# Attention and bilinear warp on one core: x1 statistics in the attention, border queries, and split window stores

**Profile.** One profiled execution on the slowest core, in us unless ns is written; L12 is line 12 of the kernel. 1 busy time (PEld: TensorE's weight loads), 2 busy tenths in 40 slices (PEclk: granted clock), 3 DMA queues, 4 the chain that ended last, 5 costly groups with the idle time before them and its releaser, 6 DMA issues.

```text
span 15112.2 us, 299363 instructions
## 1 busy us (share of the span) xinstructions
PE 12988.5 (86%) x89128; PEld 11148.0 (74%) x89128; DVE 11716.2 (78%) x28402; ACT 10190.9 (67%) x16139; POOL 6290.2 (42%) x6527
## 2 busy tenths in 40 slices
PE   6999856999999999999599995779549999999998
PEld 5888756777777777777488884767437777777777
DVE  7777754888888888888877777568548888888888
ACT  3666501888888888888466662148548888888888
POOL 0000000566666666666300000036666666666666
PEclk9999955999999999999799996579779999999999
DMA  3111265222222222222311114632112222222222
GB/s 118 40 40 40 72 183 146 55 57 56 58 56 57 56 57 56 56 56 55 115 39 40 40 40 151 168 90 56 38 27 56 57 57 56 56 56 57 56 56 48
DMA packets 2188014, 1010.08 MB, mean 67 GB/s; under 512 B 1337680, under 2 KB 2160976, under 8 KB 2177744
## 3 DMA queue, kind: packets, MB, share of 16 engines
q1 hardware_dynamic: 1843408, 885.60, 21.0%
q0 software_dynamic: 203264, 51.59, 4.4%
q10 hardware_dynamic: 139264, 50.36, 1.3%
HBM read 716.19 MB, written 270.81 MB: 65 GB/s over the span
## 4 chain that ended last, share of the span: by engine, by line
PE 49%; DVE 24%; issue 14%; DMA 4%; POOL 3%; SPq 2%; ACT 2%; DVEq 1%; POOLq 0%; ACTq 0%
PE banks L1469 16%; DVE warped L1199 9%; PE banks L1302 6%; PE banks L1456 5%; DVE space L1211 4%; PE banks L1365 3%; PE banks L1314 3%; PE banks L1333 3%; PE banks L1356 3%; PE banks L1297 3%; PE bank L1399 2%; SPq L596 2%; PE bank L1420 2%; DMA space<-x_scratch 2%; DMA neighbour_table<-entries 1%
## 5 line engine op out<-in xcount | busy, mean ns | idle before, releaser
L778 POOL DMA_INDIRECT near<-neighbour_table,idx x6144 | 6041.4, 983 | 8703.5 <-issue 7000.3
L1469 PEld LDWEIGHTS banks<-space 128*128 128x128 f32 x53248 | 6720.1, 199 | 815.7 <-ACT space L1644 220.3
L1469 PE MATMUL banks<-space 128*128 128x80 f32 x53248 | 6670.5, 281 | 113.3 <-DMA space<-window_table 84.2
L1635 ACT ACTIVATE space<-banks,cell 128x1024 f32<-128x1024 f32 x3328 | 3700.0, 1112 | 1258.6 <-PE banks L1456 1114.5
L1211 DVE TENSOR_TENSOR space<-banks,space 128x640 f32<-128x640 f32 x3328 | 2729.6, 820 | 1586.1 <-PE banks L1469 1565.0
L1644 ACT ACTIVATE space<-space 128x1024 f32<-128x1024 f32 x3328 | 3494.1, 1050 | 0.0
L1199 DVE TENSOR_REDUCE warped<-space 128x32 f32<-128x640 f32 x3328 | 2690.0, 808 | 0.0
L1456 PE MATMUL banks<-parts_of,selector 128*128 128x512 bf16 x6656 | 2115.7, 401 | 297.5 <-issue 189.9
L1456 PEld LDWEIGHTS banks<-parts_of,selector 128*128 128x128 bf16 x6656 | 633.3, 112 | 777.7 <-issue 594.1
L1553 ACT ACTIVATE space<-space,nmax 128x160 f32<-128x160 f32 x2048 | 857.6, 421 | 400.9 <-DVE nmax L915 374.5
L1376 PE MATMUL banks<-wv,space 128*128 128x128 f32 x2048 | 792.7, 491 | 278.6 <-DVE entries L992 268.0
(11 more groups left out here) (190 smaller groups left out, 14598.5 us busy)
## 6 DMA issues: line engine op xcount, KB each, us to landing
space<-window_table SPq DMA_DIRECT2D x3328, 96.0 KB
near<-neighbour_table,idx POOLq DMA_INDIRECT x6144
window_table<-space SPq DMA_DIRECT2D x40, 1664.0 KB, 14.5
space<-in_x SPq DMA_DIRECT2D x32, 2048.0 KB, 7.5
space<-in_x SPq DMA_DIRECT2D x256, 256.0 KB, 2.7
x_scratch<-space SPq DMA_DIRECT2D x256, 256.0 KB, 2.1
space<-x_scratch SPq DMA_DIRECT2D x32, 2048.0 KB, 7.4
space<-x_scratch SPq DMA_DIRECT2D x128, 512.0 KB, 3.5
```

Source lines behind the costliest of these rows:

```text
L778: pool.indirect_dma_start(near[:, k, u, h, :], None, tables[b], bass.IndirectOffsetOnAxis(idx[:, k, u, h:h + 1], 0)).then_inc(gathered[b][ ...
L1469: ins = nc.tensor.matmul(dst[:, u // 2, at:at + QR * CI], hats[:, j, u * P:(u + 1) * P], win_v[:, par, 2 * i + j, row:row + QR * CI], star ...
L1635: nc.scalar.activation(hats_of(par, k, i).rearrange("p j i -> p (j i)"), pair_bank[0][:, :, :].rearrange("p j i -> p (j i)"), ACT.Abs, bia ...
```

**Timings so far.**

| what | value |
|---|---|
| time, median of 3 runs | 15062.82 us (15059.26 to 15063.45) |
| the profiled execution's own time | 15113.96 us |
| its span in the profile | 15112.2 us |
| attention, 280 to 1450 us (1170 us) | PE busy 1164.9, DVE 841.9, ACT 716.8 us; granted clock 1.00; DMA share 0.13 |
| statistics of x1, 1850 to 1950 us (100 us) | PE 0, DVE 89.5 us; DMA share 0.75 and 0.80 in its two halves |
| table, 2400 to 2500 us (100 us) | PE busy 86.6, DVE 56.7, ACT 13.3 us; granted clock 0.50; DMA share 0.61 |
| warp, 2850 to 2900 us (50 us) | PE busy 47.2, DVE 44.0, ACT 42.9, POOL 32.9 us; granted clock 0.93 |

**Reference program.**

```python
def _L0_conv_ref(x, w_in, b_in, w_out, b_out, band):      # B, T, F, C = 2, 128, 256, 256; band = 16
    qkv = x.reshape(B * T, F, C) @ w_in.T + b_in
    q, k, v = (heads(t) for t in jnp.split(qkv, 3, axis=-1))
    scores = jnp.einsum('bhid,bhjd->bhij', q, k) / jnp.sqrt(D)
    keep = jnp.abs(i - j) <= band
    attn = jax.nn.softmax(jnp.where(keep, scores, -jnp.inf), axis=-1)
    out = jnp.einsum('bhij,bhjd->bhid', attn, v).transpose(0, 2, 1, 3).reshape(B * T, F, C)
    return (out @ w_out.T + b_out).reshape(B, T, F, C)

def _L1_conv_ref(u, w_f1, b_f1, w_f2, b_f2, w_v, b_v):
    flow = _conv1x1(jax.nn.relu(_conv1x1(u, w_f1, b_f1)), w_f2, b_f2)
    value = _conv1x1(u, w_v, b_v)
    return _periodic_bilinear(value by head, base grid + flow by head)

def _gn(v, G=32, eps=1e-5):       # mean and variance over all rows and positions, for 32 groups of 8 channels
    ...

x = x + _L0_conv_ref(_gn(x), ...)
x = x + _L1_conv_ref(_gn(x), ...)
```

**Change tried.**

- x1_out, the tile of attention's results, becomes a view of rows_in, the tile of the statistics: two halves of eight rows. A row's result is written into its half; once a half is full, its 32 group statistics are taken on VectorE during the next eight steps, four a step. The reading back of x1 for its statistics is gone. The attention loop has 16 steps a turn.
- The transposed probabilities are P + P + 2 x 32 queries a head instead of 2 x 256: each half of the keys meets the 128 queries of its own half by a transpose, and the 32 border queries of the other half by a matmul with 32 columns of the identity. The multiplication with v has four matmuls a head over 128, 32, 128 and 32 queries, instead of two over 256. The copies out of PSUM are 320 instead of 512 wide.
- The window rows of a group are stored in pieces of 13 heads, spread over the chunks of the next group, each issued behind a load of x1 rows.

```diff
--- before.py
+++ after.py
@@ -41,6 +41,7 @@
     SCALE = float(D) ** -0.5
     WIN = P + 2 * BAND
     WLO = [0, F - WIN]
+    EDGE = WIN - P
     MASKED = -1e30
     GROUPS, EPS = 32, 1e-5
     GS = C // GROUPS
@@ -56,6 +57,8 @@
     ROWS = T * F // P
     SR = 16
     SCH = ROWS // SR
+    RH = SR * P // F
+    GROUP_ROWS = 2 * RH
 
     TR = 4
     TCH = H // TR
@@ -184,10 +187,10 @@
         rsum = sb("rsum", [P, HEADS, 2])
         PSTEP = F + WLO[1]
         prob = sb("prob", [P, HEADS, 2 * PSTEP])
-        pt = att_space([P, HEADS, 2, F])
+        pt = att_space([P, HEADS, F + 2 * EDGE])
         att_t = att_space([P, NC_, F])
         x_bo = att_space([P, 2, NF, C])
-        x1_out = att_space([P, 2, NF, C])
+        x1_out = rows_in.rearrange("p h (t q) c -> p h t q c", q=NF)
 
 
         t_in = rows_space([P, 2, TR, W])
@@ -367,7 +370,8 @@
         AGAIN = -(-YT // VR)
         PEEL = AGAIN + AGAIN % 2
         AGAINS = [-(-AGAIN // 2), AGAIN // 2]
-        N_VSTORES = [3 * (H // VR // 2) + 3 * n for n in AGAINS]
+        VSETS = 6
+        N_VSTORES = [VSETS * (H // VR // 2) + VSETS * n for n in AGAINS]
 
 
         ATT_LINKS, TABLE_LINKS, PREP_LINKS, STATS_LINKS = 8, 2, 21, (9, 5)
@@ -430,14 +434,15 @@
                 stats_end(2 * b)
                 att_loads(b)
                 front(b, 0, 0)
-                step(b, 0, 0), step(b, 0, 1)
-                with eng.Fori(1, T // 2 - 2) as i:
-                    step(b, i, 0), step(b, i, 1)
-                step(b, T // 2 - 2, 0), step(b, T // 2 - 2, 1)
-                step(b, T // 2 - 1, 0), step(b, T // 2 - 1, 1, last=True)
-                stats_body(2 * b + 1, 0)
-                with eng.Fori(1, SCH // 2) as i:
-                    stats_body(2 * b + 1, i)
+
+                def rows_of(i):
+                    for r in range(GROUP_ROWS):
+                        step(b, i, r, last=isinstance(i, int) and GROUP_ROWS * i + r == T - 1)
+
+                rows_of(0)
+                with eng.Fori(1, T // GROUP_ROWS - 1) as i:
+                    rows_of(i)
+                rows_of(T // GROUP_ROWS - 1)
                 stats_end(2 * b + 1)
                 table_begin(b)
 
@@ -516,10 +521,6 @@
 
             def stats_body(s, i):
                 src = stats_source(s)
-                if s % 2 and isinstance(i, int) and i == 0:
-
-                    for k in range(2):
-                        sp.wait_ge(x1_stored[k], 16 * (T // 2) * (s // 2 + 1))
                 for k in range(2):
 
                     wait(sp, rows_read, s * SCH + 2 * i + k - 1)
@@ -544,18 +545,20 @@
             def front(b, pair, k):
                 load_next(b, 2, 0)
 
-            def store_x1(b, t, k):
+            def store_x1(b, i, r):
+
+                t, h = GROUP_ROWS * i + r, r // RH % 2
                 sp.wait_ge(x1_ready, b * T + t + 1)
-                sp.dma_start(x1[b, t].rearrange("(q p) c -> p q c", p=P), x1_out[:, k]).then_inc(x1_stored[k], 16)
-
-            def step(b, pair, k, last=False):
-                t = 2 * pair + k
+                sp.dma_start(x1[b, t].rearrange("(q p) c -> p q c", p=P), x1_out[:, h, r % RH]).then_inc(x1_stored[h], 16)
+
+            def step(b, i, r, last=False):
+                t = GROUP_ROWS * i + r
                 if not (isinstance(t, int) and t == 0):
-                    store_x1(b, t - 1, 1 - k)
+                    store_x1(b, i, r - 1)
                 if not (isinstance(t, int) and t + 3 >= T):
-                    load_next(b, t + 3, 1 - k)
+                    load_next(b, t + 3, (r + 1) % 2)
                 if last:
-                    store_x1(b, t, k)
+                    store_x1(b, i, r)
 
             def load_t(b, c, k):
                 sp.dma_start(t_in[:, k], x1[b, :, ds(c * TR, TR), :]).then_inc(t_loaded[k], 16)
@@ -580,21 +583,25 @@
 
                     sp.wait_ge(t_u_ready, b * TCH + c + 1)
                     load_t(b, c + 2, k)
-                if j == JG - 1 and k:
-
-                    store_windows(b, group, par)
-
-            def store_windows(b, group, par):
-
-                sp.wait_ge(vrows_ready, (b * (H // VR) + group + 1) * VR)
-                for x0, q, np_ in ((0, 0, P), (P, 1, P), (W, 0, XW)):
-                    for below in (0, H):
-                        if below and not (isinstance(group, int) and group * VR < YT):
-                            continue
-                        rows = min(VR, YT - group * VR) if below else VR
-                        dst = windows[b].rearrange("h x y -> x h y")[x0:x0 + np_, :, ds((group * VR + below) * CI, rows * CI)]
-                        sp.dma_start(dst, vrows[0:np_, par, q].rearrange("p h y c -> p h (y c)")[:, :, 0:rows * CI]
-                                     ).then_inc(vrows_stored[par], 16)
+                if not (isinstance(group, int) and group == 0):
+                    store_windows(b, group - 1, 1 - par, 2 * j + k, 2 * JG)
+
+            def store_windows(b, group, par, turn, turns):
+
+                again = isinstance(group, int) and group * VR < YT
+                pieces = [(below, x0, q, np_, h0) for below in ((0, H) if again else (0,))
+                          for x0, q, np_ in ((0, 0, P), (P, 1, P), (W, 0, XW)) for h0 in (0, WW // 2)]
+                if turn == 0:
+                    sp.wait_ge(vrows_ready, (b * (H // VR) + group + 1) * VR)
+                for below, x0, q, np_, h0 in pieces[turn::turns]:
+                    rows = min(VR, YT - group * VR) if below else VR
+                    dst = windows[b].rearrange("h x y -> x h y")[x0:x0 + np_, h0:h0 + WW // 2,
+                                                                 ds((group * VR + below) * CI, rows * CI)]
+                    src = vrows[0:np_, par, q].rearrange("p h y c -> p h (y c)")[:, h0:h0 + WW // 2, 0:rows * CI]
+                    sp.dma_start(dst, src).then_inc(vrows_stored[par], 16)
+
+            def table_end(b):
+                store_windows(b, NGR - 1, 1, 0, 1)
 
             def load_w(b, pair, par, k):
                 ty, tx = tile_at(pair, k)
@@ -654,7 +661,7 @@
                 pass
 
             schedule(sp, stats_body, nothing, front, step, att_loads, table_begin, table_chunk,
-                     nothing, warp_begin, warp_unit, warp_end)
+                     table_end, warp_begin, warp_unit, warp_end)
 
             for k in range(2):
                 sp.wait_ge(y_stored[k], 16 * (UNITS // 2) * B)
@@ -816,7 +823,7 @@
 
             def stats_body(s, i):
                 for k in range(2):
-                    dve.wait_ge(rows_loaded[k], 16 * (s * (SCH // 2) + i + 1))
+                    dve.wait_ge(rows_loaded[k], 16 * (s // 2 * (SCH // 2) + i + 1))
                     for g in range(GROUPS):
                         last = dve.bn_stats(bn[:, 2 * i + k, g, :], rows_in[:, k, :, g * GS:(g + 1) * GS])
                     last.then_inc(rows_read, 1)
@@ -870,31 +877,46 @@
                                   bv_in[:, :].unsqueeze(1).to_broadcast([P, NF, C]), ALU.add
                                   ).then_inc(v_ready, 1)
 
-            def add_out_bias(b, t, pair, k):
-
-                dve.wait_ge(x_loaded[k], 16 * (b * (T // 2) + pair + 1))
+            def add_out_bias(b, i, r):
+
+                t, k = GROUP_ROWS * i + r, r % 2
+                dve.wait_ge(x_loaded[k], 16 * (b * (T // 2) + RH * i + r // 2 + 1))
 
                 wait(dve, x1_ready, b * T + t - 1)
                 dve.tensor_tensor(x_bo[:, k], x_in[:, k], bo[:, :].unsqueeze(1).to_broadcast([P, NF, C]), ALU.add
                                   ).then_inc(x_bo_ready, 1)
 
-            def residual(b, t, pair, k):
-
-                n = b * T + t
+            def residual(b, i, r):
+
+                n = b * T + GROUP_ROWS * i + r
+                h = r // RH % 2
                 dve.wait_ge(y_done, n + 1)
                 dve.wait_ge(x_bo_ready, n + 1)
-
-                wait(dve, x1_stored[k], 16 * (b * (T // 2) + pair))
-                dve.tensor_tensor(x1_out[:, k], bank[0][:, :].rearrange("p (q c) -> p q c", q=NF), x_bo[:, k],
+                if r % RH == 0:
+
+                    wait(dve, x1_stored[h], 16 * RH * (b * (T // GROUP_ROWS) + i + r // GROUP_ROWS))
+
+                    wait(dve, rows_read, (2 * b + 1) * SCH + 2 * i + r // RH - 1)
+                dve.tensor_tensor(x1_out[:, h, r % RH], bank[0][:, :].rearrange("p (q c) -> p q c", q=NF), x_bo[:, r % 2],
                                   ALU.add).then_inc(x1_ready, 1)
 
+            def row_stats(b, chunk, h, turn, turns):
+
+                if turn == 0:
+                    dve.wait_ge(x1_ready, b * T + (chunk + 1) * RH)
+                n = GROUPS // turns
+                for g in range(turn * n, (turn + 1) * n):
+                    ins = dve.bn_stats(bn[:, chunk, g, :], rows_in[:, h, :, g * GS:(g + 1) * GS])
+                if turn == turns - 1:
+                    ins.then_inc(rows_read, 1)
+
             def front(b, pair, k):
-                add_out_bias(b, 0, 0, 0)
```

(68 more changed lines are left out.)

**Outcome.** New time over old: 0.9955, so close to no change.

| | before | after |
|---|---|---|
| median of 6 runs each, same chip | 15061.04 us (15056.26 to 15067.88) | 14990.39 us (14986.15 to 15008.03) |
| ratio to before | | 0.9955, 95% interval 0.9942 to 0.9968 |
| the profiled execution's own time | 15113.96 us | 14986.15 us |

The change makes the kernel faster by about 71 us (48 to 87 by the interval), where 245 was forecast.

What follows compares the result with a forecast made beforehand. TensorE was taken to set attention's rows, VectorE's wait for x1 rows to cost the table time, and TensorE to idle during the statistics. Terms -230 + 165 - 180 = -245 us gave 14820 us, range 14640 to 14990.

Steps and rivals of the forecast that it cites:

- The table stage: Neighbour-table part of both batches: spreading the stores of window rows over the next group was to save about 180 us.
- attention: Attention rows, set by TensorE at 13.1 us each: narrow matmuls were to add 0.65 us a row, 165 us over 256 rows.
- Statistics of x1: After the last x1 row: only about 25 of 139 us stay, saving about 115 us a batch, 230 in all.
- Border queries: TensorE's row: 24 transposing instructions take 2.56 us instead of 1.77, value products 1.75 instead of 1.93; together +0.65 us.
- Window stores: Store bursts make VectorE wait for x1 rows 18 us a group, about 290 over 16; spreading recovers half or more.
- the rest goes to slower table stores: Neighbour-table part: what spreading does not recover of the 290 us wait is lost to slower stores, leaving about -180.

**Why the prediction was wrong.**

The direction was right and the size was not: 14820 us was forecast with a range from 14640 to 14990, and the kernel took 14990.39 us. The change gained 71 us of the 245.

**The main cause.** The change takes 229 us of reading back and statistics out of the kernel, and gives most of that back in attention, 225 us. Of these the border queries have 156 (0.61 us in each of 256 rows), and the turns of the new sixteen-step loop, five a batch, have the rest, about 70. The table stage gains 86 us. Against the forecast two steps failed. The table stage was to gain 180 us, because half or more of the wait for x1 rows was to be recovered: 94 us short. The turns of the loop were no term of the sum at all: attention cost 225 us where 165 were forecast, 60 more. Statistics came out as forecast. By stages the sum is -90 us.

**Statistics of x1, right.** The forecast: 139 us after the last row shrink to 25, 115 us a batch. Measured: 138.6 to 23.8 and 138.4 to 23.8 us. The four group statistics a row on VectorE are hidden: with full transposes put back and the statistics kept, a row took 13.11 us as before.

**Border queries, right in sum.** The forecast: a narrow instruction costs as much as its 128-column weight load, so that transposing goes from 1.77 to 2.56 us a row and the products with v from 1.93 to 1.75, in sum +0.65 (its terms give +0.62). Measured: 2.44 and 1.87 us, and a row of 13.72 instead of 13.11 us, +0.61. Each of the two terms was off by 0.12 us, in opposite directions; that the sum is so close is luck. With the full transposes and the products over 256 queries put back, and nothing else, the kernel took 14839.18 us, 0.9844 of the time before instead of 0.9955, which is 167 us less. With 16 border columns instead of 32 a row took 13.69 us, so between these two the moving columns do not matter. That the cost is the weight load, and not a fixed cost of each instruction, fits the traces but was not separated. In attention, at full clock, the six instructions of a head's transposing took 0.61 us, 0.10 each; in the table, at half clock, four took 0.85 us, 0.21 each. The Trainium skill, "TensorE: Matmul & The Clock Gate", section "LDWEIGHTS (loading the stationary operand)", gives the load's time as its columns over 1.2, in ns, 107 ns for 128 columns. The trace comes close to this figure at full clock, and takes twice as long at half clock.

**Turns of the loop, left out.** The change makes the attention loop sixteen steps long instead of two, and the forecast put no price on it and gave no reason. At each jump back TensorE issued nothing for 2.4 us or more. At the turn looked at it was 2.6 us, with 6.8 us at a granted clock of 0.51 behind it. So a row of 13.7 us took 18 to 23 us. The kernel before with nothing but its loop made sixteen steps long was 68 us slower (42 to 93). In the gap the only transfers are three packets of the queues that bring instructions, and these queues are idle throughout the attention of a loop of two steps (198 packets against none in 1570 us). So the traces point to the fetching of instructions, though no run changed it by itself. The Trainium skill, "Runtime: NRT & Kernel Launch", section "Instruction fetch mechanics", says that a taken branch to a target outside the engine's small instruction window stalls for the fetch. The runs agree: two steps a turn show no gap, sixteen steps do. By its long rows the same loop cost 22 us a batch in the kernel before, and 28 and 45 us in the changed one; in the changed kernel's second batch each turn has two gaps (2.74 and 1.83 us in one of them) instead of one. Why is open. Where the clock stayed up behind the gap, as at some turns of the kernel with nothing but the long loop, a row took 16 us instead of 19.

**Window stores, gain twice too large.** The forecast took VectorE's wait for x1 rows behind a burst of stores, 18 us a group over 16 groups, 290 us, and expected 180 of it back. Two things were wrong. The smaller one is the 290: the last burst of a batch has no load of x1 rows behind it, and the five waits it was taken from held all three of the groups that store twice. Over the whole table stage before, the waits are 116.1 us in batch 0 and 125.5 in batch 1, seven each, 242 us. The larger one is the share that comes back. The wait did vanish, all of it. But the stage has a chain of its own: VectorE writes a row of the neighbour table, ScalarE completes and stores it, and VectorE may write its buffer again only once the store has landed, with four buffers in turn. While the window stores were spread, these table stores took 4.4 us to land instead of 2.7, and VectorE's wait for them rose from 132.0 to 208.1 us in batch 0. With the window stores alone put back together, the wait for the table stores was 128.1 us again, that for x1 rows 128.4, and the kernel took 15082.43 us. The forecast's words "the rest goes to slower table stores" named this and gave it 110 of 290 us; the wait for table stores grew by 76 us in batch 0 and by 92 in batch 1 (127.7 to 219.4), 168 of the 242. In five of eight groups it took nearly all (70.7 us a group with the stores together, 68.7 spread). With eight buffers in place of four TensorE was busy 100% over 300 us of the stage, the stage fell from 588 to 494 us a batch, and the kernel took 14786.96 us: the landing on the chain was what kept the gain.

**What is left.** The stages sum to -90 us and the medians differ by 71, which is 3 us outside the interval of 48 to 87; the profiles are single executions, and that of before was a long one.

**What to carry to other kernels.**

Before a wait is priced as gain, follow the chain that is left when it is gone: here another wait, for stores on the same transfer engines that landed after 2.7 us and were already on the chain, grew by 76 of the 116 us that the first gave back. One more set of buffers, put on top of the reordered stores, was worth more (about 200 us) than the reordering itself (77 us). When a wait is scaled up from a few samples, look at which groups they come from. Before full transposes are replaced by narrow matmuls, count instructions and not moving columns: here two transposes of 0.11 us a head became four instructions of 0.09, and with the products behind them attention lost 156 us. When a change makes a rolled loop's body long, price its turns: with sixteen steps each turn cost TensorE 2.4 to 3.1 us of idleness and then, in the turn looked at, 6.8 us at half clock.

**What was not expected of the hardware.**

- A jump back in a loop of sixteen attention steps stopped TensorE for 2.4 to 3.1 us, and the clock that fell with it cost more than the idle time itself: at one turn of batch 0 the row was 5.9 us longer, of which 2.6 us were idle.
- In the table stage with eight buffers TensorE was busy 100% for 300 us and its granted clock stayed at 0.50, where it is 1.00 in attention, also about 100% busy. Why is open.
- The transfer engines moved 287 GB/s in the groups with double stores when the table had eight buffers, against 213 GB/s with four, where VectorE waited for the table stores.
